# The inverse W transform on quarters of the array, two token tiles at a time, and a new order of the side work

## The chip, the cores and the metric

The kernel runs on one core of a Trainium2 chip. The metric is the time of one launch on the device in microseconds, as the median of several runs. A profiled execution gives the trace; its times are counted from the first instruction of the span.

## What is computed

The input x has the shape (4, 64, 64, 384): images, H, W, channels, in float32. A normalised x goes through a two-dimensional real Fourier transform, a complex two-layer block-diagonal perceptron (8 blocks of 48 channels) with gelu and a soft threshold, and the inverse transform, and is added to x. Then every token goes through a layer norm and a two-layer perceptron (384 to 1536 to 384) with gelu, and that is added too.

```python
xf = jnp.fft.rfft2(x, axes=(1, 2), norm='ortho')
# two complex block layers on xf: o1 = gelu(xf w1 + b1), o2 = o1 w2 + b2, then softshrink
out = jnp.fft.irfft2(xc, s=(H, W), axes=(1, 2), norm='ortho')      # conv branch
x = x + out
t = t + gelu(ln(t) in_weight.T + in_bias) out_weight               # perceptron on tokens
```

## The kernel before

The transforms are matrix products: forward W (WD in the table, `wdft`, L1050), forward H (HD, `hdft`), layer 1 (L1) and layer 2 (L2) on groups of frequencies, inverse H (IH, `ihdft`, L1112) and inverse W (IW, `iw`, L1182). The Nyquist column has parts of its own (NHD, NL1, NL2) in the slots that begin an image. Layers 1 and 2 and the forward H transform go through a helper, `product` (L1056), with three float16 products for one. The W and H inverses and the forward W transform are float32 matmuls.

The 16384 tokens are worked on in 32 batches of 512 tokens, that is eight image rows, in four token tiles of 128 tokens (two rows of 64). The first stages run ahead in a prologue until about 317 us. Then come 32 slots, one per batch. In slot n TensorE does the perceptron of batch n: twelve rounds m, each with `mm_up` (9 matmuls of 512 columns, L1196) and `mm_down` of two rounds earlier (12 matmuls of 384 columns, L1207). Between them stands side work for later batches: the inverse W transform of batch n+1, the spectral layers of a group 9 ahead, the forward W transform of a batch 18 ahead. So slots 0 to 13 have all kinds of side work, slots 14 to 22 no forward W transform, slots 23 to 30 only the inverse W transform, slot 31 none.

The order of the side work is written by hand in the table `SIDE` (L78): one row per m, with a list for each half, half 0 between `mm_up` and `mm_down`, half 1 after `mm_down`. In this text "half 5.1" is the second list of row m = 5. The items of a slot take the PSUM banks 6 and 7 in turn, in the order of the table; before an item TensorE waits until the item two places earlier in that order has been emptied out of its bank (`emptied`). ScalarE, VectorE and GpSimd follow the same table, each with its own part: ScalarE `spectrum_out` for WD, `l2_relu` for L2; VectorE `spectrum_low` (L603) for WD, `shrink` (four instructions, L694) for L2, `residual` (L745) for IW, and, after the last residual of a batch, its statistics (`stats_x1`, L750).

`iw` multiplies a 128x128 matrix that has two equal 64x64 blocks on its diagonal, one for each of the two image rows of a token tile, and zeros elsewhere. `load_v` (L349) brings its input from the scratch array V, so that the halves of the 128 partitions hold the even and the odd row of each of four tiles.

After the statistics VectorE goes on between its other work: `aggregate_x1` in row 7, `normalise_x1` in row 8 (L761), `x1_low` in row 9 (L767). SP then stores the spectrum of the forward W transform (`store_spectrum`, L362, which waits for the last `spectrum_low`) and issues two transposing transfers into `xT16`, a part of region_in (`transpose_x`, L411); the first `mm_up` of the next slot waits for these. `split_h` (L775, L777) makes the input of `mm_down` from gelu's output.

Of the kernel before, what the change touches and what calls it, by code (L numbers as in the profile page):

```python
# [32 lines left out]
ALU = mybir.AluOpType  # L33
# [3 lines left out]
P = 128  # L37
B, H, W, C = 4, 64, 64, 384
NB = 8
BS = C // NB  # L40
HALF = W // 2
HID = 1536
NTOK = B * H * W
TPB = 4
NT = TPB * P
NBATCH = NTOK // NT
PER_IMG = NBATCH // B
UG = 4
# [22 lines left out]
DMA = 16  # L71
# [4 lines left out]
WD, HD, L1, L2, IH, IW = "W-DFT", "H-DFT", "L1", "L2", "inverse H", "inverse W"  # L76
NHD, NL1, NL2 = "Nyquist H-DFT", "Nyquist L1", "Nyquist L2"
# [2 lines left out]
    ([(HD, 2)], [(HD, 3)]),  # L80
    ([(NHD, 0)], []),
    ([], [(L1, 0)]),
    ([(L1, 1)], [(L1, 2), (IW, 0)]),
    ([(L1, 3), (IW, 1)], [(IW, 2), (NL1, 0)]),
    ([(IW, 3), (WD, 0)], [(L2, 0)]),
    ([(WD, 1), (L2, 1)], [(L2, 2)]),
    ([(WD, 2)], [(L2, 3)]),
    ([(NL2, 0), (NL2, 1)], [(WD, 3)]),
    ([(IH, 0)], [(IH, 1)]),
    ([(IH, 2)], [(IH, 3)]),  # L90
)
SIDE_BANK = 6


def has_stage1(slot):
# [44 lines left out]
def metaformer(nc, x, w1, b1, w2, b2, w_in, b_in, w_out, dft, dft16, signs, ones, out):  # L140
    Y = nc.dram_tensor("spectrum_w", [2, H, B, HALF, 2 * C], F16, kind="Internal").ap()
    V = nc.dram_tensor("inverse_h", [2, H, B, HALF, C], F32, kind="Internal").ap()
# [5 lines left out]
    def rows_of(D, n, r, h2):  # L148

        v = D[r].rearrange("(q t two) b k c -> two b q k t c", t=TPB, two=2)[h2]  # L150
        if isinstance(n, int):
            return v[n // PER_IMG, n % PER_IMG]
        v = v[bass.ds(n // PER_IMG, 1), bass.ds(n % PER_IMG, 1)]
        return v.rearrange("b q k t c -> (b q k) t c")

    with ExitStack() as ctx:
        def sb(name, shape, dt=F32):
# [31 lines left out]
        row = sb("row", [P, 5, TPB])  # L189
# [35 lines left out]
        x3 = sb("x3", [P, 2, TPB, C])  # L225
# [75 lines left out]
        def _(sp):  # L301
# [47 lines left out]
            def load_v(n):  # L349
                for h2 in range(2):  # L350
                    for r in range(2):
                        q = h2 * 2 + r
                        sp.dma_start(v3[q * HALF:(q + 1) * HALF], rows_of(V, n, r, h2)).then_inc(v_in, DMA)

            def load_x3(n, like):
                sp.dma_start(x3[:, like % 2], x_tiles[n]).then_inc(x3_in[like % 2], DMA)
# [62 lines left out]
            def slot(n, like):  # L419
                g, q = n + LEAD2, (like + 1) % 2  # L420
                if like + 1 < NBATCH:
                    if (like + 1) % PER_IMG == 0:
                        sp.wait_ge(v_stored, (n + 1 + PER_IMG) * DMA)
                    sp.wait_ge(iw_done, (n + 1) * TPB)
                    load_v(n + 1)
                if like == 0:
                    sp.wait_ge(v_evac, LEAD2 * UG)
                    store_group(LAST_G)
                if has_stage1(like):
                    sp.wait_ge(s1_norm, (n + LEAD1 - 1) * TPB)  # L430
                    load_x1(n + LEAD1, like % 2)
                if has_stage2(like):
                    sp.wait_ge(g_evac, (g + 1) * CCH)
                    shuffle(gf, l1in[(like + LEAD2) % 2], l1_in)
                if like >= 1:
                    sp.wait_ge(out_done, n * TPB)
                    sp.dma_start(out_tiles[n - 1], x3[:, q]).then_inc(out_stored[q], DMA)
                if has_nyquist(like):
                    sp.wait_ge(nyq_g_evac, g // PER_IMG + 1)
                    shuffle(nyq_g, nyq_l1in, nyq_l1_in)  # L440
                if has_stage2(like + 1):
                    if (like + LEAD2 + 1) % PER_IMG == 0:
                        for p in range(2):
                            sp.wait_ge(y_stored[p], y_stores(g + PER_IMG - 1 + p))
                    load_cols(g + 1)
                if like + 1 < NBATCH:
                    if like >= 1:
                        sp.wait_ge(out_stored[q], ((n + 1) // 2) * DMA)
                    load_x3(n + 1, like + 1)
                if has_stage1(like):  # L450
                    sp.wait_ge(y_evac, (n + LEAD1 + 1) * TPB)
                    store_spectrum(n + LEAD1, like % 2)
                if like + 1 < NBATCH:
                    transpose_x(n + 1, like + 1)
                if has_stage2(like):
                    sp.wait_ge(v_evac, (g + 1) * UG)
                    store_group(g)
# [81 lines left out]
        def _(dve):  # L539
# [201 lines left out]
            def residual(n, t, p, bk):  # L741
                if t == 0:
                    dve.wait_ge(x3_in[p], (n // 2 + 1) * DMA)
                dve.wait_ge(iw_done, n * TPB + t + 1)
                dve.tensor_tensor(x3[:, p, t], bk[:, 0:C], x3[:, p, t], ALU.add).then_inc(x1_done, 1)  # L745

            def stats_x1(n, p):
                for t in range(TPB):
                    dve.wait_ge(x1_done, n * TPB + t + 1)
                    dve.bn_stats(stats3[:, t], x3[:, p, t]).then_inc(t_stats, 1)  # L750

            def aggregate_x1():
# [293 lines left out]
        def _(pe):  # L1046
# [129 lines left out]
                        pe.wait_ge(shrunk, ((s - 1) * 4 + 3 + hb) * 4)  # L1176
                        nyq_l2((s - 1) // PER_IMG, hb, bank[4 + hb])

            def iw(n, t, bk):
                if t == 0:  # L1180
                    pe.wait_ge(v_in, (n + 1) * 4 * DMA)
                pe.matmul(bk[:, 0:C], w_inv, v3[:, t], start=True, stop=True).then_inc(iw_done, 1)  # L1182

            def mm_up(n, like, m):
                c = n * MT + m
# [46 lines left out]
            nyq_l1(LAST_G // PER_IMG, bank[2 + W_ALONE % 2])  # L1232
            pe.wait_ge(v_evac, LAST_G * UG)
            pe.wait_ge(win_lo_done, W_STEPS)
            for t in range(TPB):
                iw(0, t, bank[IW_BANKS[t]])
            for q in range(4):
                pe.wait_ge(shrunk, (LAST_G * 4 + q - 1) * 4)
                l2(LAST_G, q, bank[4 + q % 2])
# [7 lines left out]
            def emptied(n, kind, part):  # L1247

                if kind == WD:
                    pe.wait_ge(y_evac, (n + LEAD1) * TPB + part + 1)  # L1250
                if kind == HD:
                    pe.wait_ge(g_evac, (n + LEAD2) * CCH + part + 1)
                if kind == L1:
                    pe.wait_ge(l1_act, (n + LEAD2) * 4 + part + 1)
                if kind == L2:
                    pe.wait_ge(shrunk, ((n + LEAD2) * 4 + part + 1) * 4)
                if kind == IH:
                    pe.wait_ge(v_evac, (n + LEAD2) * UG + part + 1)
                if kind == IW:
                    pe.wait_ge(x1_done, (n + 1) * TPB + part + 1)  # L1260
                if kind == NHD:
                    pe.wait_ge(nyq_g_evac, (n + LEAD2) // PER_IMG + 1)
                if kind == NL1:
                    pe.wait_ge(nyq_l1_act, (n + LEAD2) // PER_IMG + 1)
                if kind == NL2:
                    pe.wait_ge(nyq_shrunk, (n + LEAD2) // PER_IMG * 4 + 2 * part + 2)

            def slot(n, like):
                work, before = side_work(like), side_work(max(like - 1, 0))

                def side(m, half):
                    for kind, part, b, i in side_at(like, m, half):
                        if i >= 2:
                            emptied(n, *work[i - 2][2:])
                        elif like == 0:
                            pe.wait_ge(v_evac, LAST_G * UG + UG - 1 + i)
                        else:
                            emptied(n - 1, *before[i - 2][2:])
                        if kind == WD:
                            wdft(n + LEAD1, part, like % 2, bank[b])  # L1280
                        if kind == HD:
                            hdft(n + LEAD2, part, bank[b])
                        if kind == L1:
                            l1(n + LEAD2, part, l1in[(like + LEAD2) % 2], bank[b])
                        if kind == L2:
                            l2(n + LEAD2, part, bank[b])
                        if kind == IH:
                            ihdft(n + LEAD2, part, bank[b])
                        if kind == NHD:
                            nyq_hdft(bank[b])  # L1290
                        if kind == NL1:
                            nyq_l1((n + LEAD2) // PER_IMG, bank[b])
                        if kind == NL2:
                            nyq_l2((n + LEAD2) // PER_IMG, part, bank[b])
                        if kind == IW:
                            iw(n + 1, part, bank[b])

                for m in range(MT):
                    mm_up(n, like, m)
                    if m == 0 and like == 0:  # L1300
                        pe.wait_ge(x1_done, TPB)
                        for u in range(UG):
                            freed(v_evac, LAST_G, u)
                            ihdft(LAST_G, u, bank[6 + u % 2])
                    side(m, 0)
                    if m >= 2:
                        mm_down(n, like, m - 2)
                    elif like >= 1:
                        mm_down(n - 1, like - 1, MT - 2 + m)
                    side(m, 1)  # L1310
# [63 lines left out]
```

## Time and profile before

| | us |
|---|---|
| median of 3 runs | 2237.26 |
| lowest and highest run | 2236.16, 2243.4 |
| the profiled execution's own time | 2247.49 |
| its span | 2245.6 |
| TensorE matmuls, busy | 2072.2 |
| VectorE, busy | 1334.9 |
| ScalarE, busy | 863.2 |
| GpSimd, busy | 172.9 |

TensorE's matmul records overlap: a record holds the time until its result is written, and the next one starts before that. What one costs is the distance between two starts. A float32 matmul has two records with a weight load each. Waits are put down to what released them; idle time of other engines costs nothing by itself.

### The profile page before, as it was taken

Reading aid. Unit: us, or ns where it says so; the run is one execution under the profiler, and the core shown is the slowest. Engines: PE = TensorE matmul, PEld = TensorE weight load, DVE = VectorE, ACT = ScalarE, POOL = GpSimd, SP = SyncE. Lnnn points to the kernel's source line nnn. Section 1 sums busy time; section 2 is a strip of 40 time slices with the busy share of each in tenths; the row PEclk is TensorE's granted clock in tenths of the full one; section 3 lists DMA queues with packets and bytes.
Section 4 is the critical chain, followed back from the end, with each engine's and each line's share of the span. In section 5 each row is a group of like instructions: output and inputs, shape, how many; then the busy total and the mean of one; then the engine's idle time right before and its main releaser. Section 6 shows DMA issues by size and latency. Waiting matters only on the chain.

```text
span 2245.6 us, 32774 instructions
## 1 busy us (share of the span) xinstructions
PE 2072.2 (92%) x12956; PEld 1207.2 (54%) x12956; DVE 1334.9 (59%) x2762; ACT 863.2 (38%) x1403; POOL 172.9 (8%) x307
## 2 busy tenths in 40 slices
PE   4577779999999999999999999999999999999999
PEld 2355545555555555555555555555555555555554
DVE  5677765665566565566566555566656645445543
ACT  5547544444443444443444343333333322222221
POOL 2223510000000000000000000000000000000000
PEclk8778879999999999999999999999999999999999
DMA  7756643345553425553433433433333232222230
GB/s 233 221 150 198 186 107 94 81 111 127 127 127 79 106 74 127 127 127 80 116 86 100 113 102 99 99 85 72 84 99 90 65 85 71 71 57 57 57 71 29
DMA packets 263277, 235.35 MB, mean 105 GB/s; under 512 B 120522, under 2 KB 254798, under 8 KB 263124
## 3 DMA queue, kind: packets, MB, share of 16 engines
q1 hardware_dynamic: 257920, 226.15, 39.2%
q10 hardware_dynamic: 5204, 7.11, 1.1%
q8 instruction: 102, 1.67, 0.3%
q14 instruction: 51, 0.42, 0.1%
HBM read 106.60 MB, written 75.50 MB: 81 GB/s over the span
## 4 chain that ended last, share of the span: by engine, by line
PE 59%; DVE 17%; DMA 10%; SPq 7%; issue 4%; ACT 3%; POOL 1%; ACTq 0%; DVEq 0%
PE bank L1196 24%; PE bank L1207 21%; PE bank L1056 8%; DVE z L694 5%; DMA l1in<-gf 4%; PE bank L1182 4%; SPq L338 3%; DMA region_in<-x3s 3%; DMA cols<-spectrum_w 2%; SPq L411 2%; PE bank L1112 2%; DVE region_out L777 2%; DVE region_out L775 1%; SPq L362 1%; DVE y L603 1%
## 5 line engine op out<-in xcount | busy, mean ns | idle before, releaser
L1207 PE MATMUL bank<-wout_hi,region_out 128*128 128x384 f16 x3072 | 811.3, 326 | 0.0
L1196 PE MATMUL bank<-region_in,win_hi 128*128 128x512 f16 x2304 | 689.8, 381 | 24.6 <-DMA region_in<-x3s 24.6
L1031 ACT ACTIVATE region_out<-bank,bin_sb,down 128x512 f32<-128x512 f32 x384 | 298.2, 776 | 807.9 <-PE bank L1196 807.9
L1207 PE MATMUL bank<-wout_lo,region_out 128*128 128x384 f16 x1536 | 500.6, 326 | 0.0
L1196 PE MATMUL bank<-region_in,win_lo 128*128 128x512 f16 x1152 | 439.0, 381 | 0.0
L1207 PEld LDWEIGHTS bank<-wout_hi,region_out 128*128 128x128 f16 x3072 | 300.3, 98 | 210.0
L775 DVE TENSOR_SCALAR region_out<-region_out,up 128x512 f16<-128x512 f32 x384 | 185.0, 482 | 308.7 <-ACT region_out L1031 306.4
L1196 PEld LDWEIGHTS bank<-region_in,win_hi 128*128 128x128 f16 x2304 | 218.9, 98 | 271.0 <-DMA region_in<-x3s 32.4
L777 DVE SCALAR_TENSOR_TENSOR region_out<-region_out,up 128x512 f16<-128x512 f32 x384 | 288.5, 751 | 13.7
L694 DVE SCALAR_TENSOR_TENSOR z<-bank,lam,relu 64x192 f32<-64x192 f32 x512 | 212.6, 415 | 24.3 <-ACT relu L924 10.7
L663 DVE SCALAR_TENSOR_TENSOR gf<-bank,gf 96x512 f16<-96x512 f32 x128 | 87.5, 684 | 227.3 <-ACT gf L904 227.2
L1207 PEld LDWEIGHTS bank<-wout_lo,region_out 128*128 128x128 f16 x1536 | 150.3, 98 | 122.0 <-issue 27.4
L668 DVE SCALAR_TENSOR_TENSOR l2in<-o,sinv,l2in 96x512 f16<-96x512 f32 x128 | 97.7, 764 | 193.3 <-ACT l2in L917 180.8
L1196 PEld LDWEIGHTS bank<-region_in,win_lo 128*128 128x128 f16 x1152 | 112.9, 98 | 137.6 <-issue 2.5
L1050 PE MATMUL bank<-x1n,mats 128*128 128x384 f32 x256 | 120.8, 580 | 36.0 <-ACT x1n L869 30.9
L1056 PEld LDWEIGHTS bank<-mats,cols 128*96 128x96 f16 x1584 | 111.7, 130 | 57.0 <-issue 31.9
L1056 PE MATMUL bank<-mats,cols 128*96 128x128 f16 x1584 | 117.0, 227 | 26.1 <-DMA cols<-spectrum_w 23.3
L1056 PE MATMUL bank<-l1in,w 97*96 97x256 f16 x768 | 110.8, 282 | 30.1 <-DMA l1in<-gf 30.1
L924 ACT ACTIVATE relu<-bank,lam 128x384 f32<-128x384 f32 x128 | 73.9, 578 | 165.0 <-PE bank L1056 125.8
L1056 PEld LDWEIGHTS bank<-w,l2in 97*128 97x128 f16 x1536 | 85.8, 105 | 71.0 <-issue 32.0
L1056 PE MATMUL bank<-w,l2in 97*128 97x96 f16 x1536 | 96.2, 218 | 29.2 <-DVE l2in L668 21.7
L904 ACT ACTIVATE gf<-bank 96x512 f16<-96x512 f32 x128 | 75.6, 591 | 115.2 <-PE bank L1056 111.5
(90 smaller groups left out, 1609.3 us busy)
## 6 DMA issues: line engine op xcount, KB each, us to landing
x<-x_dram SPq DMA_DIRECT2D x36, 768.0 KB, 5.5
cols<-spectrum_w SPq DMA_DIRECT2D x32, 768.0 KB, 7.1
l1in<-gf SPq DMA_DIRECT2D x128, 192.0 KB, 3.9
inverse_h<-y SPq DMA_DIRECT2D x32, 768.0 KB, 4.4
region_in<-inverse_h SPq DMA_DIRECT2D x128, 192.0 KB, 5.1
out_dram<-x SPq DMA_DIRECT2D x32, 768.0 KB, 5.2
x1t<-x_dram SPq DMA_DIRECT2D x28, 768.0 KB, 7.3
spectrum_w<-y SPq DMA_DIRECT2D x92, 192.0 KB, 3.3
```

The source lines that it names most:

```text
L663: dve.scalar_tensor_tensor(lo, bk[0:PAIR, :], G_SCALE, hi, ALU.mult, ALU.subtract).then_inc(g_evac, 1)
L668: dve.scalar_tensor_tensor(lo, o1[0:PAIR, q % 2].rearrange("p (n f) -> p n f", n=2), sinv[0:PAIR, 0:1], hi, ALU.mult, ALU.subtract).then_i ...
L694: dve.scalar_tensor_tensor(dst.rearrange("p (n c) -> p n c", n=4), ps[f, :, o], lam[f, 0:1], above[f, :, o], ALU.add, ALU.min).then_inc(sh ...
L775: dve.tensor_scalar(h16[i][:, 0], h32[i], up[:, 2:3], None, ALU.mult).then_inc(h_hi, 1)
L777: dve.scalar_tensor_tensor(h16[i][:, 1], h32[i], up[:, 2:3], h16[i][:, 0], ALU.mult, ALU.subtract).then_inc(h_lo, 1)
L904: act.activation(gf[0:PAIR, 0, q].rearrange("p r f -> p (r f)"), bk[0:PAIR, :], ACT.Copy, scale=G_SCALE).then_inc(g_hi, 1)
L1031: act.activation(h32[m % HBUF], bank[m % 2][:, 0:NT], ACT.Gelu, bias=bin_sb[:, m:m + 1], scale=down[:, 0:1]).then_inc(gelu_done, 1)
L1050: pe.matmul(bk[:, 0:C], w_fwd, x1n[:, p, t], start=True, stop=True).then_inc(wdft_done, 1)
L1056: mm = pe.matmul(dst, a[:, sa], b[:, sb], start=i == 0, stop=i == 2)
L1182: pe.matmul(bk[:, 0:C], w_inv, v3[:, t], start=True, stop=True).then_inc(iw_done, 1)
L1196: mm = pe.matmul(bank[m % 2][:, 0:NT].rearrange("p (t n) -> p t n", t=TPB), w[:, k, hid], xa[:, s, :, k], start=(i == 0), stop=(i == last))
L1207: mm = pe.matmul(bank[2 + t][:, 0:C], h16[m % HBUF][:, s, t * P:(t + 1) * P], w[:, m], start=(m == 0 and part == 0), stop=(m == MT - 1 and ...
```

## The change

The inverse W transform no longer multiplies the block-diagonal 128x128 matrix. `load_v` places the rows so that the lower 64 partitions hold rows 0 to 3 of a batch and the upper 64 rows 4 to 7. A call of `iw` handles two token tiles at once, in four matmuls, each with one 64x64 block as weights at one of the four places of the array (`tile_position`), rows by the half of the partitions and columns by the half of the output partitions; the two halves of the rows write to two banks. So there are eight matmuls with 64x64 weights in a batch where there were four with 128x128. A pair needs both banks, and TensorE waits for both to be emptied ahead of it. The residuals of a pair wait for all four matmuls, and take the tiles in the order 0, 2, 1, 3. In the table the inverse W items stand together in halves 5.0 and 6.0, ahead of all of layer 2, and the forward W items follow layer 2 items.

```diff
-    ([(L1, 1)], [(L1, 2), (IW, 0)]),
-    ([(L1, 3), (IW, 1)], [(IW, 2), (NL1, 0)]),
-    ([(IW, 3), (WD, 0)], [(L2, 0)]),
-    ([(WD, 1), (L2, 1)], [(L2, 2)]),
-    ([(WD, 2)], [(L2, 3)]),
+    ([(L1, 1)], [(L1, 2)]),
+    ([(IW, 0), (IW, 1)], [(L1, 3)]),
+    ([(IW, 2), (IW, 3)], [(NL1, 0), (WD, 0)]),
+    ([(L2, 0), (WD, 1)], [(L2, 1)]),
+    ([(L2, 2), (WD, 2)], [(L2, 3)]),
...
+HT = P // 2
+PAIRED = (IW,)
+IW_TILES = (0, 2, 1, 3)
...
+    def v_rows(n, r, th):
+        v = V[r].rearrange("(q th part) b k c -> th b q k part c", part=TPB, th=2)[th]
+        return v[n // PER_IMG, n % PER_IMG]
...
-                        sp.dma_start(v3[q * HALF:(q + 1) * HALF], rows_of(V, n, r, h2)).then_inc(v_in, DMA)
+                        sp.dma_start(v3[q * HALF:(q + 1) * HALF], v_rows(n, r, h2)).then_inc(v_in, DMA)
...
-                    sp.wait_ge(iw_done, (n + 1) * TPB)
+                    sp.wait_ge(iw_done, (n + 1) * 2 * TPB)
...
-                dve.wait_ge(iw_done, n * TPB + t + 1)
-                dve.tensor_tensor(x3[:, p, t], bk[:, 0:C], x3[:, p, t], ALU.add).then_inc(x1_done, 1)
+                dve.wait_ge(iw_done, n * 2 * TPB + (t // 2 + 1) * 4)
+                i = IW_TILES[t]
+                dve.tensor_tensor(x3[:, p, i], bk[:, 0:C], x3[:, p, i], ALU.add).then_inc(x1_done, 1)
...
-            def iw(n, t, bk):
-                if t == 0:
+            def iw(n, j, banks):
+                if j == 0:
                     pe.wait_ge(v_in, (n + 1) * 4 * DMA)
-                pe.matmul(bk[:, 0:C], w_inv, v3[:, t], start=True, stop=True).then_inc(iw_done, 1)
+                for th in range(2):
+                    for row in range(2):
+                        rows, to = slice(row * HT, (row + 1) * HT), slice(th * HT, (th + 1) * HT)
+                        pe.matmul(banks[row][to, 0:C], w_inv[rows, rows], v3[rows, 2 * j + th], start=True, stop=True,
+                                  tile_position=(row * HT, th * HT)).then_inc(iw_done, 1)
...
-            for t in range(TPB):
-                iw(0, t, bank[IW_BANKS[t]])
+            for j in range(2):
+                iw(0, j, [bank[b] for b in IW_BANKS[2 * j:2 * j + 2]])
...
-                        if i >= 2:
-                            emptied(n, *work[i - 2][2:])
...
+                        paired = kind in PAIRED
+                        if paired and part % 2 == 1:
+                            continue
+                        for k in range(i, i + 1 + paired):
+                            if k >= 2:
+                                emptied(n, *work[k - 2][2:])
...
-                            iw(n + 1, part, bank[b])
+                            iw(n + 1, part // 2, both)
```

## Rows read from the trace of the kernel before

**Rows 1.** The page, part 1: busy time, share of the span, instructions.

```profile
PE 2072.2 (92%) x12956; PEld 1207.2 (54%) x12956; DVE 1334.9 (59%) x2762; ACT 863.2 (38%) x1403; POOL 172.9 (8%) x307
```

**Rows 2.** Waits of TensorE, 317 to 2246 us: total, times, longest.

```profile
PE bank L1056 <- DMA l1in<-gf: 27.2, 23, 2.2
PE bank L1196 <- DMA region_in<-x3s: 24.6, 15, 2.9
...
```

**Rows 3.** Three slots by window: busy us (instructions), clock, DMA share, GB/s.

```profile
583.00:648.10 65.10, 62.35 (x397) 36.20 (x397) 40.32 (x84) 27.06 (x44) 3.33 (x7) 1.00 0.44 110
1613.90:1674.40 60.50, 59.40 (x389) 34.86 (x388) 36.14 (x72) 22.93 (x36) 1.40 (x3) 1.00 0.36 92
1844.70:1894.00 49.30, 49.30 (x262) 26.12 (x260) 24.58 (x49) 10.97 (x16) 1.40 (x3) 1.00 0.26 64
```

**Rows 4.** The inverse W line L1182: durations in ns, minimum/median/maximum.

```profile
L1182 PEld LDWEIGHTS bank<-region_in,mats x256: 186/190/338, 295.2 to 2167.7; 128*128 128x128 f32 x128
L1182 PE MATMUL bank<-region_in,mats x256: 484/486/977, 295.2 to 2168.0; 128*128 128x384 f32 x128
```

**Rows 5.** Instructions of TensorE in one slot: start, duration, what [idle before].

```profile
616.87 0.81 PE L1182 MATMUL bank<-region_in,mats 128*128 128x384 f32 x2
617.52 0.81 PE L1050 MATMUL bank<-x1n,mats 128*128 128x384 f32 x2
...
620.11 0.68 PE L1056 MATMUL bank<-w,l2in 97*128 97x96 f16 x12
620.62 0.60 PE L1196 MATMUL bank<-region_in,win_hi 128*128 128x512 f16 x2
...
622.57 0.81 PE L1050 MATMUL bank<-x1n,mats 128*128 128x384 f32 x2
623.49 0.68 PE L1056 MATMUL bank<-w,l2in 97*128 97x96 f16 x12
...
648.09 0.60 PE L1196 MATMUL bank<-region_in,win_hi 128*128 128x512 f16 x2 [1.50 <-DMA region_in<-x3s]
```

**Rows 6.** Instructions of TensorE around the Nyquist layer 2.

```profile
832.93 0.59 PE L1196 MATMUL bank<-region_in,win_hi 128*128 128x512 f16 x2
833.36 0.38 PE L1196 MATMUL bank<-region_in,win_lo 128*128 128x512 f16 x1
833.67 0.70 PE L1056 MATMUL bank<-w,nyq_l2in 97*64 97x96 f16 x12
835.20 0.70 PE L1056 MATMUL bank<-w,nyq_l2in 97*64 97x96 f16 x12 [0.83 <-DVE z L694]
835.83 0.34 PE L1207 MATMUL bank<-wout_hi,region_out 128*128 128x384 f16 x1
```

**Rows 7.** Instructions of VectorE in the slot of rows 5.

```profile
617.72 0.56 DVE L745 TENSOR_TENSOR x<-bank,x 128x384 f32<-128x384 f32 x1 [1.49 <-PE bank L1182]
618.19 1.93 DVE L750 BATCH_NORM_STATS2 stats<-x 128x6 f32<-128x384 f32 x4
620.04 0.54 DVE L603 TENSOR_TENSOR y<-bank,y 128x384 f16<-128x384 f32 x1
620.50 0.48 DVE L775 TENSOR_SCALAR region_out<-region_out,up 128x512 f16<-128x512 f32 x1
...
621.68 1.76 DVE L694 SCALAR_TENSOR_TENSOR z<-bank,lam,relu 64x192 f32<-64x192 f32 x4
623.96 0.56 DVE L603 TENSOR_TENSOR y<-bank,y 128x384 f16<-128x384 f32 x1 [0.53 <-ACT y L876]
624.89 1.76 DVE L694 SCALAR_TENSOR_TENSOR z<-bank,lam,relu 64x192 f32<-64x192 f32 x4 [0.37 <-ACT relu L924]
...
638.25 0.56 DVE L603 TENSOR_TENSOR y<-bank,y 128x384 f16<-128x384 f32 x1
```

**Rows 8.** Instructions of ScalarE and SP in the same slot.

```profile
624.27 0.58 ACT L924 ACTIVATE relu<-bank,lam 128x384 f32<-128x384 f32 x1 [0.35 <-PE bank L1056]
...
641.12 4.93 SPq L411 DMA_TRANSPOSE region_in<-x3s  x2
```

More of the change, by code:

```diff
@@ L743, in residual @@
                     dve.wait_ge(x3_in[p], (n // 2 + 1) * DMA)
-                dve.wait_ge(iw_done, n * TPB + t + 1)
-                dve.tensor_tensor(x3[:, p, t], bk[:, 0:C], x3[:, p, t], ALU.add).then_inc(x1_done, 1)
+                dve.wait_ge(iw_done, n * 2 * TPB + (t // 2 + 1) * 4)
+                i = IW_TILES[t]
+                dve.tensor_tensor(x3[:, p, i], bk[:, 0:C], x3[:, p, i], ALU.add).then_inc(x1_done, 1)
             def stats_x1(n, p):
-                for t in range(TPB):
-                    dve.wait_ge(x1_done, n * TPB + t + 1)
+                for i, t in enumerate(IW_TILES):
+                    dve.wait_ge(x1_done, n * TPB + i + 1)
                     dve.bn_stats(stats3[:, t], x3[:, p, t]).then_inc(t_stats, 1)
@@ L1234, in _ @@
             pe.wait_ge(win_lo_done, W_STEPS)
-            for t in range(TPB):
-                iw(0, t, bank[IW_BANKS[t]])
+            for j in range(2):
+                iw(0, j, [bank[b] for b in IW_BANKS[2 * j:2 * j + 2]])
             for q in range(4):
@@ L1272, in side @@
                     for kind, part, b, i in side_at(like, m, half):
-                        if i >= 2:
-                            emptied(n, *work[i - 2][2:])
[L1275 to L1278, printed above, removed]
+                        paired = kind in PAIRED
[4 more added lines that the diff above has]
+                                emptied(n, *work[k - 2][2:])
+                            elif like == 0:
+                                pe.wait_ge(v_evac, LAST_G * UG + UG - 1 + k)
+                            else:
+                                emptied(n - 1, *before[k - 2][2:])
+                        both = (bank[b], bank[2 * SIDE_BANK + 1 - b])
                         if kind == WD:
```

## Prediction

> **What bounds the kernel now.** I read the page first, then the waits of TensorE, then three slots by window, then the instructions of one slot in order of time. The page shows TensorE busy for 92% of the span [rows 1]. From 317 us on, where the 32 slots run, its waits have two sources that matter: the shuffle transfers into l1in (27.2 us in 23 waits) and the transposes into region_in (24.6 us in 15 waits) [rows 2]. So TensorE is the bound, but not alone. A slot's length says how. Slots come in three kinds, by which leads still have work: 0 to 13 hold everything, 14 to 22 no forward W transform, 23 to 31 only the perceptron and (to 30) the inverse W. A slot of the last kind is busy for all of its 49.30 us, one of the second for 59.40 of 60.50, one of the first for 62.35 of 65.10, all at a granted clock of 1.00, the 2.4 GHz level [rows 3]. In the last two kinds a microsecond of TensorE is a microsecond of time. The first kind ends with a wait of 1.50 us for the transposes [rows 5], and these hang on VectorE: from the last residual at 617.72 to the last spectrum_low at 638.25 it runs nearly without a break [rows 7]. Then SP issues the four stores of the spectrum and, from 641.12, the transposes [rows 8], and they land for the next slot at 648.09 [rows 5]. Fifteen waits are one per slot 0 to 13 and the one ahead of slot 0. So in 14 slots the chain inverse W, residual, VectorE's queue, SP, transposes sets the end; in 17 TensorE's own work does.
>
> **The inverse W itself.** Each old matmul is two passes in the trace, each with its own weight load: 256 records for 128 matmuls [rows 4]. One takes 0.65 us of TensorE from its start to the next operation's (616.87 to 617.52) [rows 5], so a pass is 0.325. Four make 2.60 us a slot; a pair, as the change groups them, 1.30. The new pair has four matmuls, each on a 64x64 quarter of the array, each again two passes over 384 columns: eight passes of 0.325, if a pass's length goes by the columns that stream through and not by the size of the array it fills: of twelve matmuls with 96 such columns the 97*64 form takes 0.63 us with its entry and exit, the 97*128 form 0.51 [rows 5, 6].
>
> How many of the eight run at once is shown by no row here: no matmul of the trace uses half the rows. The bounds are 8 x 0.325 = 2.60 us (none) and 2 x 0.325 = 0.65 us (four tiles at once). I choose by the order of the instructions. The two passes of one matmul follow each other in the queue [rows 4], and they use the same quarter, so the second can't start before the first is through. All starts in the trace are in the order of the program. So the second tile's first pass starts together with the first tile's second pass, not earlier; the third tile's first with the second tile's second; and so on. Eight passes then lie in five steps: 5 x 0.325 = 1.62 us. The pair is not halved, it grows.
>
> Beside it the pair pays for going into the tiled arrangement and out. The one operation of the trace with a narrower array is the Nyquist layer 2, 97*64. Into it, from the last matmul of the layer in front (833.36) to its first (833.67), it takes 0.31 us, where two of these matmuls in a row lie 0.215 apart (832.93 to 833.36): 0.095 more. Out of it, its twelve matmuls and the way to the next take 835.20 to 835.83 = 0.63 [rows 6], where the 97*128 form takes 620.11 to 620.62 = 0.51 [rows 5]: 0.12 more. Together 0.21 us for each pair. The Trainium skill, "TensorEngine Tiling (Array Packing)", Key Properties, has the rule behind it, and it speaks against this change: changing the tiling mode drains TensorE. By that rule the 0.21 is paid twice a slot, as the rows have it.
>
> So a new pair costs 1.62 + 0.21 = 1.83 us against 1.30: +0.53, and +1.06 a slot. Unknown is how far the weight loads hide. The float32 load takes 190 ns [rows 4], and today the next one lies under the running pass. If none hid for the four first passes, that is 0.76 us more a pair; if it costs as little as the rows show, nothing. I take nothing, since the order alternates between row halves; one load per pair uncovered behind the switch would be +0.19.
>
> **The order.** Moved: the inverse W leaves halves 4.1, 5.0, 5.1 and 6.0 of the table and stands in 5.0 and 6.0; L1 part 3 goes from 5.0 to 5.1, Nyquist L1 and forward W 0 to 6.1, layer 2 part 0 to 7.0, part 1 to 7.1, part 2 to 8.0. Nothing is added or removed on ScalarE, GpSimd or SP; the loads of V are four transfers of the same size at the top of the slot, long before use; the wait for iw_done on SP is met by then as now. PE waits for both banks at a pair's start; behind that wait stand the pair and the next layer matmuls. For the first pair the later bank is L1 part 2's: a whole mm_up, 1.95 us [rows 5], lies between, enough for one activation. For the second it is L1 part 3's, with the same cover. Without it the wait would cost the activation, under 1 us.
>
> Now VectorE in slots 0 to 13, counted from the end of the second pair (before: 617.52, the next matmul's start). Before, it starts the last residual 0.20 later [rows 5, 7]. After, both residuals of a pair come when all four tiles are through, so two stand ahead of the statistics: 0.47 more (617.72 to 618.19). Then statistics 1.85, split 1.18, spectrum_low 0.46 [rows 7]: it is through at 0.20 + 0.94 + 1.85 + 1.18 + 0.46 = 4.63. Its next piece is shrink of layer 2 part 0, which now stands a half later. TensorE gets there after mm_down 1.95, forward W 0.65, mm_up 1.95, and spends 0.51 on it [rows 5]: 5.06. From there relu starts 0.27 later and shrink 0.62 after that (before, layer 2 part 1 ends at 623.49 + 0.51 = 624.00, relu starts at 624.27, shrink at 624.89) [rows 5, 7, 8]: 5.95. So VectorE idles 1.3 us. Before, the same stretch had idle spells of 0.53 and 0.37 [rows 7], 0.9 together. All else up to the last spectrum_low is the same work, and I find one more gap of 0.1 (shrink of part 2 waits for its relu). The chain is longer by 0.47 + 1.4 - 0.9 = 1.0 us. Between 0, if the idle spells come out as before, and 2, if the tight spots add up: forward W 2 now waits for the shrink of part 1, only mm_up and one layer 2 item (2.46 us) behind it. VectorE ends that shrink no sooner than 5.95 + 1.8 + 0.46 + 1.18 + 1.8 = 11.2 (shrink, spectrum_low, split, shrink) [rows 7]; TensorE is there at 5.06 + 0.65 + 1.95 + 0.51 + 1.95 + 0.51 = 10.6 [rows 5], so it stands 0.6 us or more. That stall is covered, as the old order's 0.27 (622.57 + 0.65 to 623.49) [rows 5] is: the wait for the transposes at the slot's end, 1.50 before, would be 1.50 + 1.0 - 0.33 = 2.2 us. If that cover went, the stall would cost its 0.6 a slot. In slots 14 to 22 the chain holds no spectrum_low and no stores (4 x 0.46 less, and the 2.3 us from 638.81 to 641.12) [rows 7, 8], which is why they show no wait for the transposes; 1 us more stays hidden.
>
> **The sum,** against the profiled execution's 2247.5 us: 14 x (1.06 + 1.0) = 28.8; 17 x 1.06 = 18.0; the two pairs ahead of slot 0 about 1. That is +48, so 2295. The median of the runs lies 0.46% lower (2237.3), so 2295 x 0.9955 = **2285 us**.
>
> **Rivals.** (1) The four tiles run together in both passes, because a pass that waits for its quarter doesn't hold up the next tile. Then a pair is 0.65 + 0.21 = 0.86, -0.44, and a slot -0.88: 17 x -0.88 = -15.0, and in the 14 slots -0.88 + 1.0 = +0.1, 14 x 0.1 = 1.7. That is -13: 2224 us, -0.6%, faster. It turns at the reorder's price: with 1.5 us a slot on the chain it would be within 0.3%. For it: the four quarters share no cell. Against it: the in-order starts of every matmul in the trace. The Trainium skill, "TensorE: Matmul & The Clock Gate", Part 3, has both: tiles at different positions start some 4 ns apart, and matmuls start and end strictly in program order. By the first sentence alone this rival holds; with the second, the forecast does. (2) The tiles don't overlap at all, the change doesn't do what it says: a pair is 2.60 + 0.21 = 2.81, +1.51, a slot +3.02: 17 x 3.02 + 14 x 4.02 = 107.6: 2344 us. For it: two passes of float32 may hold the operand paths that the neighbour needs; no row shows tiles together. Against it: only that they are separate quarters. (3) Tiles as forecast, but the order costs VectorE's chain nothing: 48 - 14 = +34, 2271 us; it lies inside the forecast's range.
>
> **How the numbers follow.** Forecast with (3) 0.57, own range 2271 (chain at zero) to 2316 (a load uncovered in each pair, chain at 2 us: +18 and +14). Rival (1) 0.28, from 2214 (chain 0.3 us longer) to 2238 (2 us). Rival (2) 0.15. The range takes in these two, 2214 to 2316, and leaves out rival (2). About 0.3% is what a measurement of this kernel can tell from no change: of rival (1) two thirds are faster than that, the rest is within; of the forecast 0.03 falls within, through waits that I overlook on both sides. Faster 0.19, same 0.12, slower 0.69.
>
> **What would show it.** Starts of the eight passes of a pair: five steps of 0.325 us (forecast), two (rival 1), eight (rival 2). From a pair's first start to the next operation 1.8 us. Some 0.1 us on each side of a pair. A slot of 23 to 30 at 50.3 us instead of 49.3. VectorE idle for over 1 us ahead of the first shrink, a wait of forward W 2 for z, and waits for the transposes that grow from 1.5 to about 2.2 us. It would be wrong if the tiles start in another pattern, or if slots 0 to 13 change by something other than the pair's growth plus 1 us.

## The result and the profile after

The changed kernel takes 2226.34 us (median of 5 runs, 2224.59 to 2231.27) against 2238.08 (5 runs): a ratio of 0.9941, 95% interval 0.9916 to 0.9966. It is faster by 0.6%, where 2285 and slower was forecast. Rival (1) had 2224.

Its profiled execution took 2231.27 us. The page, part 1, beside [rows 1], and the waits of TensorE from 317 us on, beside [rows 2]:

```profile
PE 2050.4 (92%) x13212; PEld 1169.3 (52%) x13212; DVE 1333.0 (60%) x2762; ACT 863.6 (39%) x1403; POOL 173.2 (8%) x307
```

```profile
PE bank L1065 <- DMA l1in<-gf: 26.7, 23, 1.7
PE bank L1209 <- DMA region_in<-x3s: 25.2, 14, 3.0
PE bank L1059 <- DVE z L702: 7.9, 14, 0.6
PE bank L1065 <- DVE z L702: 3.7, 2, 2.6
```

TensorE is busy for 22 us less. One wait is new: forward W 2 stands 0.56 us for `shrink` in each of 14 slots. The same three slots as in [rows 3], by window (busy us and instructions of TensorE, weight loads, VectorE, ScalarE, GpSimd, then clock, DMA share, GB/s):

```profile
574.66:640.12 65.46, 61.91 (x404) 35.09 (x404) 40.22 (x84) 27.15 (x44) 3.33 (x7) 1.00 0.44 109
1605.87:1665.66 59.79, 58.66 (x397) 33.78 (x396) 36.33 (x72) 22.93 (x36) 1.40 (x3) 1.00 0.36 93
1833.74:1882.26 48.52, 48.52 (x269) 24.92 (x268) 24.37 (x49) 10.97 (x16) 1.40 (x3) 1.00 0.27 65
```

Slots of the last two kinds are shorter by 0.78 and 0.71 us (the mean of slots 23 to 30 is 49.29 before and 48.53 after, 0.76 less); the slot of the first kind is 0.36 longer. Over all slots, by the starts of their first `mm_up` in the two traces: 0 to 13 take 926.7 us against 927.4, 14 to 22 547.2 against 550.7, 23 to 31 444.1 against 450.2. So the gain lies in the slots that TensorE bounds, and the fourteen others gave theirs back.

These sums also hold stretches at a lower granted clock, which fall in other slots in each trace. Slot 15 of the changed kernel takes 68.43 us, 2.7 more than before: the Nyquist layer 2 waits 2.6 us for `shrink` there, 1.4 more than in the old order (e1 below has the same 2.6), and from 1349.13 to 1353.41 the granted clock is 0.50, the 1.2 GHz level. In the run e3 below, which has the same wait, the clock stays at 1.00 and the slot takes 65.57:

```profile
1349.67 1.17 PE L1065 MATMUL bank<-w,nyq_l2in 97*64 97x96 f16 x12 [2.58 <-DVE z L702]
1349.13:1353.41 4.28, 3.74 (x21) 2.27 (x22) 3.03 (x8) 0.84 (x2) 0.00 (x0) 0.50 0.49 92
1295.24:1360.81 65.57, 62.60 (x476) 37.58 (x474) 39.40 (x78) 25.92 (x41) 1.40 (x3) 1.00 0.34 88
```

The other eight slots of 14 to 22 gained 0.77 us each. In slots 0 to 13 such stretches stand behind some of the waits for the transposes (before in slots 1, 7 and 11, behind waits of 2.0 to 2.9 us, after in slot 12, behind 3.0). In the six slots whose granted clock is 1.00 in every trace of this study (2 to 5, 9, 13) the mean is 65.06 us before and 65.49 after, 0.43 more. (The prologue differs by 6 us between the two traces; over all traces of this study it ends between 308.7 and 317.3 us, without an order by kernel.)

A pair, among the instructions of TensorE in order of time:

```profile
1854.49 0.59 PE L1209 MATMUL bank<-region_in,win_hi 128*128 128x512 f16 x2
1854.93 0.38 PE L1209 MATMUL bank<-region_in,win_lo 128*128 128x512 f16 x1
1855.23 0.88 PE L1194 MATMUL bank<-region_in,mats 64*64 64x384 f32 x8
1856.04 0.34 PE L1220 MATMUL bank<-wout_hi,region_out 128*128 128x384 f16 x1
```

From its first start to the next operation it takes 0.81 us, and 0.31 instead of 0.215 lie between it and the last matmul ahead of it: 0.81 + 0.09 = 0.90 for the pair, where two old matmuls took 1.30 [rows 5]. How its eight passes lie is shown by short windows on that line alone. The view counts every instruction under way in the stretch:

```profile
1855.20:1855.28 0.08, 0.04 (x4) 0.05 (x4) 1.00 0.00 0
1855.28:1855.58 0.30, 0.30 (x4) 0.16 (x8) 1.00 0.00 0
1855.58:1855.66 0.08, 0.08 (x8) 0.00 (x0) 1.00 0.00 0
1855.66:1856.00 0.34, 0.34 (x8) 0.00 (x0) 1.00 0.00 0
```

Four passes start at once, nothing starts in the next 0.30 us, then the other four start at once. In the trace the four starts lie 7 ns apart each, the second four 0.373 us behind the first. The second four are the ones that raise `iw_done`, which each of the four matmuls does once, with its last pass; so the first four are the first passes of the four quarters. That is two steps, not five.

### The profile page after: what moved, and what is told of

Same layout as the page of the kernel before. It is cut to its first block, busy times and chain, and to the rows that moved or that the text cites. A ratio compares the mean times of both kernels' runs of the same rounds, so it can differ in the third digit from the quotient of the medians.

```text
span 2229.3 us, 33317 instructions
## 1 busy us (share of the span) xinstructions
PE 2050.4 (92%) x13212; PEld 1169.3 (52%) x13212; DVE 1333.0 (60%) x2762; ACT 863.6 (39%) x1403; POOL 173.2 (8%) x307
## 4 chain that ended last, share of the span: by engine, by line
PE 64%; DVE 12%; DMA 10%; SPq 6%; issue 3%; ACT 3%; POOL 1%; ACTq 0%; DVEq 0%
PE bank L1209 27%; PE bank L1220 24%; PE bank L1065 8%; DMA l1in<-gf 4%; DVE z L702 3%; SPq L346 3%; DMA region_in<-x3s 3%; PE bank L1194 2%; SPq L419 2%; PE bank L1121 2%; DMA cols<-spectrum_w 2%; SPq L370 1%; DVE x L792 1%; DVE y L611 1%; DVE x3s L776 1%
## 5 line engine op out<-in xcount | busy, mean ns | idle before, releaser
L920 ACT ACTIVATE o<-bank,l_down 96x512 f32<-96x512 f32 x128 | 86.8, 678 | 134.4 <-PE bank L1065 115.7
L1065 PE MATMUL bank<-l1in,w 97*96 97x256 f16 x768 | 109.2, 280 | 28.7 <-DMA l1in<-gf 28.7
```

The source lines that it names most:

```text
L920: act.activation(o1[0:PAIR, q % 2], bk[0:PAIR, :], ACT.Gelu, scale=l1_down[0:PAIR, :]).then_inc(l1_act, 1)
L1065: mm = pe.matmul(dst, a[:, sa], b[:, sb], start=i == 0, stop=i == 2)
```

## Experiments

Two questions: in which pattern the passes of the quarters run, and where the gain of slots 0 to 13 went. All ratios are to the kernel before, with runs on the same chip. The last four columns are from the trace of each kernel's profiled execution, by the starts of the first `mm_up` of a slot; the last is the mean of the six slots at a granted clock of 1.00 in every trace.

| kernel | median us | ratio [95%] | slots 0-13 | 14-22 | 23-31 | one of 2-5, 9, 13 |
|---|---|---|---|---|---|---|
| before | 2238 to 2240 | 1 | 927.4 | 550.7 | 450.2 | 65.06 |
| changed | 2226.34 | 0.9941 [0.9916, 0.9966] | 926.7 | 547.2 | 444.1 | 65.49 |
| e1 order alone | 2254.43 | 1.0060 [1.0042, 1.0077] | 942.4 | 551.2 | 450.2 | 66.17 |
| e2 pairs, old layer 2 order | 2221.52 | 0.9913 [0.9896, 0.9931] | 923.0 | 543.3 | 444.1 | 65.16 |
| e3 halves by quarter | 2228.67 | 0.9961 [0.9946, 0.9976] | 926.7 | 544.7 | 444.5 | 65.57 |
| e4 quarters of the diagonal | 2269.77 | 1.0132 [1.0111, 1.0153] | 938.2 | 558.9 | 458.3 | 66.06 |
| e5 pairs early | 2210.29 | 0.9864 [0.9843, 0.9884] | 909.5 | 543.0 | 444.1 | 64.15 |
| e6 the same, 128x128 | 2236.99 | 0.9991 [0.9978, 1.0003] | 921.9 | 550.1 | 450.2 | 64.92 |
| e7 rows together | 2230.70 | 0.9956 [0.9939, 0.9972] | 926.6 | 545.6 | 444.1 | 65.41 |
| e8 changed, transposes first | 2202.54 | 0.9828 [0.9808, 0.9848] | 898.0 | 545.7 | 444.1 | 63.67 |
| e9 e5, transposes first | 2183.55 | 0.9753 [0.9731, 0.9775] | 884.5 | 542.8 | 444.2 | 62.65 |
| e10 before, transposes first | 2211.13 | 0.9871 [0.9851, 0.9891] | 899.1 | 553.5 | 450.2 | 63.63 |

### e1: the order without the quarters

The kernel of before with the table of the changed one; its four items are single matmuls of 128x128.

> The old 128x128 inverse W matmuls, each alone, in the changed kernel's table: the order without the quarters. Theory A (VectorE's chain sets slots 0 to 13 and the new order makes it longer): in those 14 slots the chain grows by the idle spell ahead of the first shrink, about 0.5 us more than before, and by at most 0.5 for the residuals; slots 14 to 30 stay at 60.5 and 49.3 us. So 7 to 14 us slower than before, a ratio of 1.003 to 1.006. Rival B (the order is what gains, by spreading layer 2): faster than before by some of the 12 us that the whole change gained, ratio 0.995 to 0.998, in slots 0 to 13. Rival C (the order is worth nothing): ratio 1.000 within 0.001.

It came out 0.6% slower, all of it in slots 0 to 13: 942.4 - 927.4 = 15.0 us, 1.07 a slot. Rivals B and C fall: the order costs, as theory A has it, at or just over the upper end of its 7 to 14 us. Waits of TensorE from 317 us on:

```profile
PE bank L1196 <- DMA region_in<-x3s: 27.4, 14, 3.0
PE bank L1056 <- DMA l1in<-gf: 26.4, 23, 1.8
PE bank L1050 <- DVE z L694: 7.9, 14, 0.6
```

The wait for `shrink` is the one of the changed kernel to the tenth, so it belongs to the order and not to the quarters.

### e2: the pairs with the old order of forward W and layer 2

```diff
-    ([(IW, 2), (IW, 3)], [(NL1, 0), (WD, 0)]),
-    ([(L2, 0), (WD, 1)], [(L2, 1)]),
-    ([(L2, 2), (WD, 2)], [(L2, 3)]),
+    ([(IW, 2), (IW, 3), (WD, 0)], [(NL1, 0), (L2, 0)]),
+    ([(WD, 1), (L2, 1)], [(L2, 2)]),
+    ([(WD, 2)], [(L2, 3)]),
```

> The pairs on quarters as in the changed kernel, in halves 5.0 and 6.0, but forward W and layer 2 in the order of before (forward W 0 and layer 2 part 0 in row 6, parts 1 and 2 in row 7, part 3 in 8.1). Theory A: the idle spell of 1.38 us of VectorE ahead of the first shrink goes down to about 0.9 as before, so slots 0 to 13 get 0.5 us shorter or a little more: 5 to 12 us less than the changed kernel, 2215 to 2221 us at the median, ratio to before 0.989 to 0.992. Rival B (the order gains): 5 to 10 us more than the changed kernel, ratio 0.997 to 1.000. Rival C: as the changed kernel, 0.994.

4.8 us less than the changed kernel at the median, 3.7 in slots 0 to 13, just under theory A's 5 to 12; the two intervals overlap, so the times alone hardly tell it from no difference. The mechanism is in the trace: VectorE's idle spell ahead of the first `shrink` is 0.26 us, with 0.63 more ahead of a `spectrum_low` (614.05 and 616.44), where the changed kernel has 1.38. Forward W 0 behind the pair pays a part of it: it now waits for a bank that a residual has to empty.

```profile
608.26 0.88 PE L1194 MATMUL bank<-region_in,mats 64*64 64x384 f32 x8
609.89 0.91 PE L1059 MATMUL bank<-x1n,mats 128*128 128x384 f32 x2 [0.76 <-DVE x L754]
```

### e3: two column halves, one after the other, on each quarter

```diff
-                        pe.matmul(banks[row][to, 0:C], w_inv[rows, rows], v3[rows, 2 * j + th], start=True, stop=True,
-                                  tile_position=(row * HT, th * HT)).then_inc(iw_done, 1)
+                        for hf in range(2):
+                            cc = slice(hf * C // 2, (hf + 1) * C // 2)
+                            mm = pe.matmul(banks[row][to, cc], w_inv[rows, rows], v3[rows, 2 * j + th, cc], start=True,
+                                           stop=True, tile_position=(row * HT, th * HT))
+                        mm.then_inc(iw_done, 1)
```

> The changed kernel with each matmul of a pair cut into two of 192 columns, and the two halves of one quarter next to each other in the program: a quarter has four passes in the queue (two of each half) before the next quarter's first. Theory D (each quarter takes its passes from the queue on its own, a pass that waits holds up only its own quarter): the first passes of all four quarters start within 0.1 us of each other, the pair takes about 0.90 us plus what the additional weight loads show, at most 0.3 us more. Rival E (it is only one waiting pass that can be passed by): the second quarter's first pass starts with the first quarter's third or fourth pass, 0.3 us or more after the first, and the pair takes 1.3 us or more, so a slot of the last kind is 0.8 us or more longer than 48.5.

The pair among TensorE's instructions, then its line in short windows:

```profile
1850.13 0.90 PE L1196 MATMUL bank<-region_in,mats 64*64 64x192 f32 x16
1850.96 0.34 PE L1223 MATMUL bank<-wout_hi,region_out 128*128 128x384 f16 x1
```

```profile
1850.10:1850.20 0.10, 0.07 (x4) 0.07 (x6) 1.00 0.00 0
1850.20:1850.33 0.13, 0.13 (x4) 0.13 (x8) 1.00 0.00 0
1850.33:1850.40 0.07, 0.07 (x8) 0.07 (x7) 1.00 0.00 0
...
1850.50:1850.56 0.06, 0.06 (x12) 0.06 (x6) 1.00 0.00 0
```

Sixteen passes start in four groups of four, and the pair takes 0.83 us to the next operation, 0.02 more. The program names all four passes of the first quarter ahead of the second quarter's first. The records do not name a quarter; but the last group again holds the four passes that raise `iw_done`, one for each quarter, and the groups follow each other by 0.16 us or more, so each group is read as one pass of each quarter. Then the second quarter's first pass starts 13 ns after the first quarter's, ahead of three passes that the program names before it. Rival E falls: a quarter goes on with its own passes, whatever the program names in front of them for another quarter, up to the depth of three that this run has. Where the order changes is not shown: the records hold no place in TensorE's queue, so the passes of the quarters may already have stood interleaved in it, by the way the program was built.

### e4: two quarters, one token tile at a time

```diff
-                pe.matmul(bk[:, 0:C], w_inv, v3[:, t], start=True, stop=True).then_inc(iw_done, 1)
+                for row in range(2):
+                    rows = slice(row * H, (row + 1) * H)
+                    pe.matmul(bk[rows, 0:C], w_inv[rows, rows], v3[rows, t], start=True, stop=True,
+                              tile_position=(row * H, row * H)).then_inc(iw_done, 1)
```

> The kernel of before, its order and its placement of V, with each token tile's matmul replaced by two 64x64 matmuls on the two quarters of the diagonal, one token tile at a time: narrower tiles and four switches in and out a slot, but two quarters of four in use. Theory D: the two quarters run together, a tile takes the 0.65 us of before plus a switch in and out of 0.25, so a slot grows by 1.0 us: slots 23 to 30 at 50.3 us against 49.3, and 25 to 32 us in all, ratio 1.011 to 1.015. Rival F (the switch is what costs little and the overlap does little): the two run one after the other, 1.30 us a tile and 0.25, a slot grows by 3.6 us, ratio about 1.05.

```profile
1978.76 0.33 PE L1210 MATMUL bank<-wout_lo,region_out 128*128 128x384 f16 x1
1978.92 0.33 PE L1210 MATMUL bank<-wout_hi,region_out 128*128 128x384 f16 x1
1979.17 0.86 PE L1184 MATMUL bank<-region_in,mats 64*64 64x384 f32 x4
1979.97 0.61 PE L1199 MATMUL bank<-region_in,win_hi 128*128 128x512 f16 x2
```

A tile takes 0.80 us to the next operation and 0.25 instead of 0.16 ahead of it: 0.89 for half of a pair's work, against 0.65. The two quarters run together, and each way in and out costs 0.24. A slot of the last kind takes 50.3 us, 1.0 more, as theory D has it. So two quarters at a time lose here; four quarters, two tiles in one way in and out, make the gain.

### e5 and e6: the pairs one mm_up earlier, on quarters and with 128x128

```diff
-    ([(L1, 1)], [(L1, 2)]),
-    ([(IW, 0), (IW, 1)], [(L1, 3)]),
-    ([(IW, 2), (IW, 3)], [(NL1, 0), (WD, 0)]),
-    ([(L2, 0), (WD, 1)], [(L2, 1)]),
-    ([(L2, 2), (WD, 2)], [(L2, 3)]),
+    ([(L1, 1)], [(L1, 2), (L1, 3)]),
+    ([(IW, 0), (IW, 1)], [(IW, 2), (IW, 3)]),
+    ([(WD, 0)], [(NL1, 0), (L2, 0)]),
+    ([(WD, 1), (L2, 1)], [(L2, 2)]),
+    ([(WD, 2)], [(L2, 3)]),
```

> The pairs of the changed kernel in halves 5.0 and 5.1 in place of 5.0 and 6.0, L1 part 3 ahead of them in 4.1, forward W and layer 2 as in the kernel of before. Theory A (VectorE's chain from the second pair on sets slots 0 to 13): the second pair comes one mm_up earlier, 1.95 us, and the transposes land so much earlier; the wait for them, about 2 us a slot, goes down to under 0.5, and slots 0 to 13 take 63.5 to 64.2 us in place of 65.5: 18 to 28 us less than the changed kernel, 2198 to 2209 us, ratio to before 0.982 to 0.987. Slots 14 to 30 stay at 59.8 and 48.5. Rival G (something else ends these slots, the shuffles or the stores of the spectrum): within 5 us of the changed kernel, ratio 0.992 to 0.996.

> The same order as in the run with the pairs early, but with the old 128x128 inverse W matmuls, one for each tile. It shows what of that run is the order and what the quarters. Theory: TensorE is the bound in all slots once the wait for the transposes is gone, so the quarters are worth 0.78 us a slot everywhere, 24 us in all: this kernel at 2222 to 2233 us, ratio 0.992 to 0.998. Rival: in slots 0 to 13 the quarters are worth nothing or less, since the chain sets the end: within 13 to 17 us of the run with the pairs early.

e5 gained 17 us in slots 0 to 13 (926.7 to 909.5), a little under the 18 to 28 expected, and its wait for the transposes did not go: 22.5 us in 15 waits. Instructions of SP and TensorE at the end of a slot of e5:

```profile
631.09 2.24 SPq L370 DMA_DIRECT2D spectrum_w<-y  x4
633.37 5.00 SPq L419 DMA_TRANSPOSE region_in<-x3s  x2
```

```profile
640.36 0.60 PE L1209 MATMUL bank<-region_in,win_hi 128*128 128x512 f16 x2 [1.52 <-DMA region_in<-x3s]
```

The transposes still stand behind the four stores, and these behind the last forward W item, wherever the pairs are. Theory A had the chain begin at the pairs and left out this second way into it; rival G named the stores, but not the size. e6 missed its time too, for the same wait (2237 against 2222 to 2233). The two together are clear: 2237.0 - 2210.3 = 26.7 us for the quarters in the same order, 0.86 a slot, in slots 0 to 13 as in the others (12.4 us of it). By the slots at a granted clock of 1.00 it is 0.77 in the first kind and 0.76 in slots 23 to 30. The rival of e6 falls.

### e7: neighbours share their rows

```diff
-                for th in range(2):
-                    for row in range(2):
+                for row in range(2):
+                    for th in range(2):
```

> The changed kernel with the order of the four matmuls of a pair turned: both column halves of the lower rows first, then those of the upper rows, so that neighbours share their rows (and their input partitions) and not their columns. Theory D (each quarter takes its passes on its own): no difference, four first passes within 0.03 us, a pair 0.90 us, slots of the last kind 48.5 us, ratio 0.993 to 0.996. Rival (a weight load hides only if the rows alternate, as the prediction had it): each pair 0.1 to 0.4 us longer, a slot of the last kind 48.7 to 49.3 us, 6 to 25 us more than the changed kernel.

No difference that the runs can tell: 444.1 us in slots 23 to 31 to the tenth, and the pair as it was:

```profile
1855.75 0.88 PE L1194 MATMUL bank<-region_in,mats 64*64 64x384 f32 x8
1856.56 0.34 PE L1220 MATMUL bank<-wout_hi,region_out 128*128 128x384 f16 x1
```

### e8, e9, e10: the transposes ahead of the stores of the spectrum

```diff
+                if like + 1 < NBATCH:
+                    transpose_x(n + 1, like + 1)
                 if has_stage1(like):
                     sp.wait_ge(y_evac, (n + LEAD1 + 1) * TPB)
                     store_spectrum(n + LEAD1, like % 2)
-                if like + 1 < NBATCH:
-                    transpose_x(n + 1, like + 1)
```

> The changed kernel with one thing turned on SP: the two transposes of the next batch are issued ahead of the four stores of the spectrum, not behind them. Theory A (the chain pairs, VectorE, SP, transposes sets the end of slots 0 to 13): the transposes leave SP 2.3 us sooner (the stores' issue, 630.97 to 633.20) or more, the wait for them, some 1.8 us a slot, goes; slots 0 to 13 take 63.6 to 64 us in place of 65.5: 20 to 27 us less than the changed kernel, 2199 to 2207 us, ratio to before 0.982 to 0.986. Rival H (the transposes wait for the transfer engines or for VectorE's last split, whatever SP does): within 6 us of the changed kernel.

> The kernel with the pairs early, with the same turn on SP. There the wait for the transposes is still some 1.5 us a slot, because they stand behind the stores, and these behind the last forward W item. Theory A: the wait goes, slots 0 to 13 take 62.4 to 62.8 us in place of 64.1: 17 to 24 us less than that kernel, 2186 to 2194 us, ratio 0.976 to 0.980. Rival H: within 6 us of 2210.

> The kernel of before with the same turn on SP and nothing else. Theory A: the wait of 1.50 us at the end of slots 0 to 13 goes: 63.5 us in place of 65.05, about 20 us less than before, ratio 0.990 to 0.992. Against the changed kernel with the same turn it then shows the change without the chain: the quarters' 0.78 us a slot in 31 slots, less the new wait of forward W 2 (0.56 a slot in 14) and with the old wait of layer 2 gone (0.27): 16 to 22 us between the two. Rival H: ratio 0.997 to 1.000.

The wait for the transposes is gone from all three. Waits of TensorE from 317 us on, in e8 and in e9:

```profile
PE bank L1065 <- DMA l1in<-gf: 27.6, 23, 2.3
PE bank L1059 <- DVE z L702: 7.9, 14, 0.6
PE bank L1065 <- DVE z L702: 3.7, 2, 2.6
```

```profile
PE bank L1065 <- DMA l1in<-gf: 26.4, 23, 1.6
PE bank L1065 <- DVE z L702: 3.2, 3, 1.4
PE bank L1065 <- ACT o L920: 0.4, 1, 0.4
```

Slots 0 to 13 get 28.7, 25.0 and 28.3 us shorter than without the turn, 1.8 to 2.1 a slot, and rival H falls. That is more than forecast for e9 and e10, which came out below their ranges (2183.55 against 2186 to 2194; 0.9871 against 0.990 to 0.992). In the six slots at a granted clock of 1.00 the turn gave 1.82, 1.50 and 1.43 us, close to the waits. The rest lies in slots where the wait had been followed by a lower clock, as slot 12 of the changed kernel:

```profile
1104.19 1.03 PE L1209 MATMUL bank<-region_in,win_hi 128*128 128x512 f16 x2 [3.02 <-DMA region_in<-x3s]
1104.19:1112.75 8.56, 8.55 (x48) 4.94 (x49) 1.83 (x3) 1.64 (x3) 0.00 (x0) 0.66 0.95 241
```

It took 68.46 us; in e8 slot 12 took 63.80, at 1.00. So in those slots the end was set by the transposes, before and after. e9 is faster than both kernels, 2.5% under the one before.

The difference of e10 and e8 missed too: it is 8.6 us at the median, not 16 to 22, and in slots 0 to 13 only 1.1. With the transposes out of the way the quarters' 0.76 a slot meets the new order's stalls on TensorE, which were covered until then. In e8's slot they are 0.73 us ahead of forward W 2 and 0.2 ahead of layer 2 part 1, measured as distances between starts less the usual ones, and smaller ones of 0.1 and 0.07 behind forward W items: 1.10, or 0.83 more than the 0.27 that the old order stood. So the two nearly cancel, and the six slots at a clock of 1.00 differ by 0.04 us. The estimate had only the 0.56 that the view of waits names.

## Why the prediction was wrong

**The step that failed** is the one that laid the eight passes in five steps: "So the second tile's first pass starts together with the first tile's second pass, not earlier". The four first passes start 7 ns apart; two steps, as rival (1) had it. A pair costs 0.90 us where 1.83 was forecast, and a slot 0.76 less instead of 1.06 more. The argument behind it, that all starts in the trace are in program order, was true of that trace, but there no two neighbours used different parts of the array, so it could not tell a rule of the engine from a lack of room. The pair itself and e3 show that the passes named for one quarter do not hold up the others. Which premise gave way stays open: that a quarter's passes follow each other in the queue, which [rows 4] do not show for quarters, or that a waiting pass holds up what stands behind it. Of the two sentences of the Trainium skill that were weighed, "TensorE: Matmul & The Clock Gate", Part 3, the one on tiles starting a few ns apart agrees with 7 ns here; the one on starts strictly in program order agrees with e3 only if the queue held the passes interleaved, which no run here shows. The forecast's 0.57 rested on that order, with both bounds written down and nothing measured between them.

**The ends of a pair** came out near their price. 0.21 was forecast from the narrower Nyquist layer 2 [rows 6]. Measured are 0.09 ahead, 0.05 in the first step (0.373 instead of 0.325) and 0.11 behind, 0.25 in all, and e4 pays 0.24 for each of its four. The rule of the Trainium skill, "TensorEngine Tiling (Array Packing)", Key Properties, that a change of tiling mode drains TensorE agrees with a price at both ends; that it is a drain no run shows. Whether a part of the 0.25 is a weight load is not separated; what the prediction gave as its reason for taking none, that the order alternates between row halves, is not it, for with the rows together the pair costs the same (e7). The top of the range was added up wrongly besides: one uncovered load of 0.19 in each of 62 pairs is 12 us, not 18.

**The order** came out as costed too, 1.0 us a slot against the 1.07 of e1. VectorE's instructions in the changed kernel, from the residuals on, with idle time in brackets, beside [rows 7]:

```profile
608.75 1.02 DVE L754 TENSOR_TENSOR x<-bank,x 128x384 f32<-128x384 f32 x2 [0.64 <-PE bank L1194]
609.69 1.93 DVE L759 BATCH_NORM_STATS2 stats<-x 128x6 f32<-128x384 f32 x4
...
614.64 1.77 DVE L702 SCALAR_TENSOR_TENSOR z<-bank,lam,relu 64x192 f32<-64x192 f32 x4 [1.38 <-ACT relu L933]
...
630.38 0.56 DVE L611 TENSOR_TENSOR y<-bank,y 128x384 f16<-128x384 f32 x1
```

The idle spell ahead of the first `shrink` is 1.38 us (1.3 forecast). From the pair's end at 607.73 + 0.81 = 608.54 to the end of the last `spectrum_low` at 630.94 it is 22.4 us, before 638.81 - 617.52 = 21.3: 1.1 longer. Forward W 2 stands for 0.73 us (0.6 or more forecast): 618.93 + 0.51 to 620.17. The wait for the transposes grew to 1.68 us only, not 2.2, since TensorE came later by the smaller stalls that were not counted: 1.50 + 1.1 - 0.83 (the stalls net of the old order's, as in e8) is 1.8.

```profile
618.93 0.68 PE L1065 MATMUL bank<-w,l2in 97*128 97x96 f16 x12
620.17 0.91 PE L1059 MATMUL bank<-x1n,mats 128*128 128x384 f32 x2 [0.56 <-DVE z L702]
640.13 0.61 PE L1209 MATMUL bank<-region_in,win_hi 128*128 128x512 f16 x2 [1.68 <-DMA region_in<-x3s]
```

**The bound** was read rightly: of the 17 slots 16 gained the whole difference of TensorE's work, 14 ended with the transposes (e8 to e10). Missing were that these have two ways in, VectorE's chain and the stores in front of them on SP (e5); that the new order makes the Nyquist layer 2 wait 2.6 us in slot 15, where it waited 1.2; and that a wait can cost more than its length, where the granted clock is lower behind it.

**The sum** with the right pattern is rival (1)'s: -13 us and 2224, measured -11.7 and 2226.3. That the two agree so well is in part luck. By the slots at full clock 17 x -0.76 = -12.9, and the quarters' -0.76 with the order's +1.07 leave +0.3 in each of slots 0 to 13 (0.43 measured), 4 to 6 us. In the two traces slots 14 to 31 gained 9.6 us and slots 0 to 13 another 0.7, as the stretches at a lower clock fell in slots 1, 7 and 11 before and in 12 and 15 after (slot 15 took 2.9 more than in e3).

## What to carry over

Where both sizes of a block-diagonal operand's blocks fit a part of the array, try as many independent parts as possible between one way into the tiled arrangement and the way out: each way in and out cost 0.24 to 0.25 us here, so one tile at a time lost (e4) and two at a time gained. Before giving a new order of side work any credit, look at the chain behind it: here the new order made VectorE's chain longer, and one turn on SP, transposes ahead of stores, was worth more than the change itself (e8 against the changed kernel, 24 us). And a pattern that no row shows should get its chances from its bounds, not from an order seen where nothing could overlap.

## What was not expected of the hardware

Passes on different quarters do not start in the order of the kernel's source: in e3, as its groups are read, the second quarter's first pass started 13 ns after the first quarter's, ahead of three passes named before it; whether TensorE or the building of the program turned them is open. Four 64x64 float32 matmuls of 384 columns took 0.81 us together, where one 128x128 takes 0.65. Two and four quarters took the same time (0.80 and 0.81 us to the next operation), and the four did so whether neighbours shared rows or not. Behind a wait of 3.02 us for the transposes the granted clock was 0.66 over the next 8.56 us, behind one of 2.58 us for `shrink` 0.50 over 4.28 us; behind the same wait for `shrink` in e3 the slot kept 1.00.
